# Latent attention plus expert layer: first query heads and masks loaded under the last query blocks, no barrier ahead of attention

### Which function is being tuned?

```python
q_c = _rms_norm(x @ wq_down.T, q_norm_w)
q_nope = (q_c @ wq_up.T).reshape(bs, seq_len, NH, D_NOPE)          # 16 heads of 128
q_pe = (q_c @ wq_rope.T).reshape(bs, seq_len, NH, D_ROPE)          # 16 heads of 64
kv_c = _rms_norm(x @ wkv_down.T, kv_norm_w)                        # rank 512
kv_up = (kv_c @ wkv_up.T).reshape(bs, seq_len, NH, D_NOPE + D_V)
k_rope_shared = (x @ wk_rope.T).reshape(bs, seq_len, 1, D_ROPE)
...  # rotary embedding of q_pe and k_rope_shared
scores = jnp.einsum('bqhd,bkhd->bhqk', q, k) * scale               # causal, 4096 keys
probs = jax.nn.softmax(jnp.where(causal, scores, -jnp.inf))
out = jnp.einsum('bhqk,bkhd->bqhd', probs, v).reshape(bs, seq_len, NH * D_V) @ wo.T
x = _layernorm(x + out)
...  # then a gated MLP of width 8192 plus a routed one of 1024, and a second layernorm
```

### Which lines change?

The barrier between the two stages is taken out; engines wait for single semaphores instead. The buffers for masks, for the first two query heads and for `wkg` move into memory of `qpe`, `tC` and `tD`, which nothing uses any more once the rotary part is done, so they can be loaded while the query blocks still run. At the start of the kernel the first quarter of `wkv` is loaded ahead of the first chunk of the core's own tokens, and the broadcast of `pos` into `rsb` waits until four chunks of latents are done.

```diff
+        qn_sl = [qpe[0][:].bitcast(BF16)[:, i * TOK:(i + 1) * TOK] for i in range(2)]
+        qp_sl = [qpe[1][:].bitcast(BF16)[:, i * TOK:(i + 1) * TOK] for i in range(2)]
+        tri = tC[:].bitcast(BF16)[:, 0:128]
+        wkg = [tD[:].bitcast(BF16)[:, i * TOK:(i + 1) * TOK] for i in range(2)]
...
         def a_sp():
-            syn.dma_start(rsb[:], pos.partition_broadcast(128)).then_inc(p_small, 16)
-            syn.wait_ge(s_freq, 4)
+            syn.wait_ge(p_mm, 4)
+            syn.dma_start(rsb[:], pos.partition_broadcast(128)).then_inc(p_if, 16)
...
-            syn.wait_ge(a_spp, 16 * 32)
-            for i in range(4):
-                syn.wait_ge(a_spn[i], 16 * 2 * NH // 4)
+                if h == 3:
+                    syn.wait_ge(a_spp, 16 * 32)
+                    for i in range(4):
+                        syn.wait_ge(a_spn[i], 16)
+                    for k in range(2):
+                        syn.dma_start(qn_sl[k], qspn[k]).then_inc(c_qn[k], 16)
+                        syn.dma_start(qp_sl[k][0:64, :], qspp[k]).then_inc(c_qp[k], 16)
...
         def a_pool():
-            load_own(0)
             for q in range(4):
                 gps.dma_start(wkv[:, q * 2304:q * 2304 + 2304],
                               wkvh[q]).then_inc(p_wkv[q], 16)
+                if q == 0:
+                    load_own(0)
...
+            gps.wait_ge(a_rp, 4)
+            gps.dma_start(tri, trim).then_inc(c_msk, 16)
+            for i in range(2):
+                gps.dma_start(qp_sl[i][64:128, :], qpm).then_inc(c_msk, 16)
             gps.wait_ge(p_krm, 16)
...
         def a_act(): / a_dve():
-            wait_ge(p_small, 48)
+            wait_ge(p_small, 32)
-            vec.wait_ge(p_if, 64)
+            vec.wait_ge(p_if, 80)
...
-        stage_end()
         stA.close()
...
         def c_sp():
-            for h in range(NH):
+            for i in range(4):
+                syn.wait_ge(a_spn[i], 16 * 2 * NH // 4)
+            for h in range(2, NH):
                 load_q(h)
...
         def c_pe():
             ten.wait_ge(c_msk, 48)
+            ten.wait_ge(a_qe, 2 * NH)
...
         def c_act():
+            for i in range(4):
+                sca.wait_ge(a_spn[i], 16 * 2 * NH // 4)
+            sca.wait_ge(a_qe, 2 * NH)
...
         def c_dve():
+            for i in range(4):
+                vec.wait_ge(a_spn[i], 16 * 2 * NH // 4)
```

More of the change, by code:

```diff
@@ L145, in build_nc @@
         kr_bf = sb("kr_bf", [128, S], BF16, stBC)
+        qpe = [sb("qpe_e", [128, TOK], F32, stBC), sb("qpe_o", [128, TOK], F32, stBC)]
+        tC = sb("tC", [128, TOK], F32, stBC)
+        tD = sb("tD", [128, TOK], I32, stBC)
+        qn_sl = [qpe[0][:].bitcast(BF16)[:, i * TOK:(i + 1) * TOK] for i in range(2)]
+        qp_sl = [qpe[1][:].bitcast(BF16)[:, i * TOK:(i + 1) * TOK] for i in range(2)]
+        tri = tC[:].bitcast(BF16)[:, 0:128]
+        wkg = [tD[:].bitcast(BF16)[:, i * TOK:(i + 1) * TOK] for i in range(2)]
+        c_msk = sem("c_msk")
+        c_qn = [sem(f"c_qn{i}") for i in range(2)]
+        c_qp = [sem(f"c_qp{i}") for i in range(2)]
+        c_wkg = [sem(f"c_wkg{i}") for i in range(2)]
         stA = ExitStack()
@@ L153, in build_nc @@
         rsb = sbA("rsb", [128, TOK], F32)
-        qpe = [sbA("qpe_e", [128, TOK], F32), sbA("qpe_o", [128, TOK], F32)]
-        tC = sbA("tC", [128, TOK], F32)
-        tD = sbA("tD", [128, TOK], I32)
         ifr = sbA("ifr", [128, 32], F32)
@@ L462, in a_act @@
             turned(31)
-            sca.wait_ge(p_small, 48)
+            sca.wait_ge(p_small, 32)
             for g in range(2 * NRC):
@@ L518, in a_dve @@
             second = tables(slice(512, 1024))
-            vec.wait_ge(p_small, 48)
+            vec.wait_ge(p_small, 32)
             vec.wait_ge(p_sin, 2)
@@ L601, in build_nc @@
         VK = [V0] + [sbC(f"VK{i}", [128, S], BF16) for i in range(2)]
-        wkg = [sbC(f"wkgC{i}", [128, NKC * 256], BF16) for i in range(2)]
         def buf(h):
             return 1 + h % 2 if h else 0
-        qn_sl = [sbC(f"qnC{i}", [128, TOK], BF16) for i in range(2)]
-        qp_sl = [sbC(f"qpC{i}", [128, TOK], BF16) for i in range(2)]
         P = [sbC(f"P{i}", [128, 1024], BF16) for i in range(3)]
@@ L611, in build_nc @@
         on = [sbC(f"on{i}", [128, TOK], BF16) for i in range(2)]
-        tri = sbC("tri", [128, 128], BF16)
         acc = [sbC(f"accC{i}", [128, 128], F32) for i in range(2)]
@@ L624, in build_nc @@
         pO = [ps(f"pOC{i}", [128, 512], stC) for i in range(2)]
[L626 to L629, removed]
         c_s = sem("c_s")
@@ L687, in load_q @@
                     syn.wait_ge(c_s, NG * (h - 1))
-                syn.dma_start(qn_sl[h % 2][:], qspn[h]).then_inc(c_qn[h % 2], 16)
+                syn.dma_start(qn_sl[h % 2], qspn[h]).then_inc(c_qn[h % 2], 16)
                 syn.dma_start(qp_sl[h % 2][0:64, :], qspp[h]).then_inc(c_qp[h % 2], 16)
-            for h in range(NH):
+            for i in range(4):
+                syn.wait_ge(a_spn[i], 16 * 2 * NH // 4)
+            for h in range(2, NH):
                 load_q(h)
@@ L697, in load_wkg @@
                     gps.wait_ge(c_b, side_no[h - 2, 15] + 1)
-                gps.dma_start(wkg[h % 2][:].rearrange("p (c o) -> p c o", c=NKC),
+                gps.dma_start(wkg[h % 2].rearrange("p (c o) -> p c o", c=NKC),
                               wku_r[:, :, h * 256:(h + 1) * 256]
                               ).then_inc(c_wkg[h % 2], 16)
-            gps.dma_start(tri[:], trim).then_inc(c_msk, 16)
-            for i in range(2):
-                gps.dma_start(qp_sl[i][64:128, :], qpm).then_inc(c_msk, 16)
             for h in range(1, 4):
@@ L753, in scores @@
                     if b == t - 1:
-                        mm = ten.matmul(dst[:, 0:128], ident[:], tri[:],
+                        mm = ten.matmul(dst[:, 0:128], ident[:], tri,
                                         start=False, stop=True)
```

### What does the profiler show before the change?

The page is one execution under the profiler, slowest core; times in us unless marked ns, Lnnn a source line. Parts: engine busy times, 40 slices in busy tenths (PEclk is TensorE's granted clock), DMA queues, the critical chain, the costliest instruction groups (busy, mean ns, idle before and its releaser), DMA issues.

```text
span 2884.7 us, 49150 instructions; the slowest of 8 cores (2877.9 to 2884.7 us)
## 1 busy us (share of the span) xinstructions
PE 2752.2 (95%) x18296; PEld 1490.9 (52%) x18296; DVE 1347.1 (47%) x2557; ACT 803.2 (28%) x1570; POOL 110.5 (4%) x211
## 2 busy tenths in 40 slices
PE   6999989999999999899999999999999999999997
PEld 4754336667666676544444444444444444444442
DVE  4332427778878778845598430212213030211216
ACT  2434006666666666511300000000000000000002
POOL 1100000000000000000000000000000000000000
PEclk9999999999999999999999999999999999999999
DMA  9744343400101000043556444444444444444412
GB/s 156 127 77 81 81 100 60 83 15 11 20 11 20 11 15 12 2 147 61 123 124 117 73 73 77 82 75 73 75 80 80 74 73 77 82 75 73 74 29 117
DMA packets 50083, 203.24 MB, mean 70 GB/s; under 512 B 5888, under 2 KB 18176, under 8 KB 33408
## 3 DMA queue, kind: packets, MB, share of 16 engines
q0 software_dynamic: 34752, 161.53, 32.3%
q1 hardware_dynamic: 15104, 38.57, 4.0%
HBM read 346.90 MB, written 14.68 MB: 125 GB/s over the span
## 4 chain that ended last, share of the span: by engine, by line
PE 83%; DVE 8%; issue 4%; ACT 3%; DMA 1%; DVEq 0%; SPq 0%; POOL 0%; ACTq 0%; POOLq 0%
PE pg L1086 17%; PE pu L1086 17%; PE pd L1104 16%; PE pkvA L329 4%; PE pd L1068 4%; PE pBC L720 3%; PE pSC L749 3%; PE pTC L782 3%; PE pkvA L382 3%; PE pSC L751 3%; PE pOC L795 3%; PE pkvA L422 3%; DVE nmx L868 2%; PE pBC L728 2%; DVE Pt L878 1%
## 5 line engine op out<-in xcount | busy, mean ns | idle before, releaser
L1086 PE MATMUL pg<-x1T,W 128*128 128x512 bf16 x2304 | 520.8, 379 | 1.7 <-ACT x1T L1120 1.7
L1086 PE MATMUL pu<-x1T,W 128*128 128x512 bf16 x2304 | 520.8, 379 | 0.0
L1104 PE MATMUL pd<-W,OH 128*128 128x512 bf16 x2304 | 500.6, 379 | 5.3 <-DVE xs L1230 5.3
L1245 DVE TENSOR_TENSOR OH<-gs,pu 128x512 bf16<-128x512 bf16 x144 | 99.0, 687 | 737.9 <-PE pu L1086 729.9
L1137 ACT ACTIVATE gs<-pg 128x512 bf16<-128x512 f32 x144 | 86.0, 597 | 1261.5 <-PE pg L1086 1261.4
L868 DVE TENSOR_REDUCE nmx<-pSC 128x1 f32<-128x1024 f32 x320 | 355.7, 1112 | 51.6 <-PE pSC L751 31.4
L836 ACT ACTIVATE P<-pSC,nmx 128x1024 bf16<-128x1024 f32 x320 | 328.5, 1027 | 171.1 <-DVE nmx L868 170.9
L1104 PEld LDWEIGHTS pd<-W,OH 128*128 128x128 bf16 x2304 | 223.9, 98 | 280.5 <-issue 13.5
L1086 PEld LDWEIGHTS pg<-x1T,W 128*128 128x128 bf16 x2304 | 225.3, 98 | 273.2 <-issue 1.9
L1086 PEld LDWEIGHTS pu<-x1T,W 128*128 128x128 bf16 x2304 | 225.4, 98 | 271.6
L1227 DVE TENSOR_TENSOR xs<-xs,pd 128x512 f32<-128x512 f32 x256 | 175.6, 688 | 255.6 <-PE pd L1104 255.6
(11 more groups left out here) (172 smaller groups left out, 2078.6 us busy)
## 6 DMA issues: line engine op xcount, KB each, us to landing
W<-wgu POOLq DMA_DIRECT2D x72, 1024.0 KB, 8.2
W<-wdn POOLq DMA_DIRECT2D x36, 1024.0 KB, 8.2
W<-xz POOLq DMA_DIRECT2D x24, 512.0 KB, 8.5
W<-wo POOLq DMA_DIRECT2D x4, 2048.0 KB, 35.2
xs<-xr SPq DMA_DIRECT2D x8, 1024.0 KB, 16.0
stg<-rw SPq DMA_DIRECT2D x16, 512.0 KB, 5.0
out<-xs SPq DMA_DIRECT2D x8, 1024.0 KB, 4.0
W<-wqd POOLq DMA_DIRECT2D x12, 512.0 KB, 5.9
```

The source lines that it names most:

```text
L1086: mm = ten.matmul(bank[:], gu(gi)[:, o:o + 128], x1T[:, dc * TOK + tt * 512:dc * TOK + tt * 512 + 512], start=(dc == 0), stop=(dc == NDC - 1))
L1104: mm = ten.matmul(pd(n), OH[:, o:o + 128], wd(u)[:, ic * 512:ic * 512 + 512], start=(ic == 0), stop=(ic == 7))
```

### What were the times without the change?

| | |
|---|---|
| time, median of 3 runs (us) | 2888.07 (2885.55 to 3123.02) |
| the profiled execution's own time / its span (us) | 2885.73 / 2884.7 |
| spans of the 8 cores (us) | 2877.9 to 2884.7 |
| TensorE busy | 2752.2 us, 95% of the span |
| VectorE, ScalarE busy | 1347.1 us (47%), 803.2 us (28%) |
| share of TensorE in the chain that ended last | 83% |
| first matmul starts, first score of attention starts (us) | 20.22, 420.66 |

### What did the forecast say?

The prediction took TensorE, busy for 95% of the span, to bound the kernel. Gains of 11.5 us at the stage boundary and 2.5 at the start sum to 14 us, for 2874 us, range 2864 to 2884.

### What happened to the run time?

The kernel needs nearly the same time, 0.45% less.

The time falls from 2887.6 to 2874.6 us: the ratio is 0.9955 with a 95% interval of 0.9940 to 0.9969, 13.0 us less.

What follows compares the result with a forecast made beforehand.

Steps and rivals of the forecast that it cites:

- Both places: The stage boundary and the kernel's start, gaps in TensorE's work; what is taken out there should reach the end.
- would wait only for VectorE's last scaling: At the stage boundary, TensorE waits only for VectorE's last eviction and starts near 411.4 us, where it started at 420.66.
- TensorE would keep its clock: First matmuls after the stage boundary should no longer run at the lower clock; counted within the 11.5 us.
- The barrier was what held the loads back: At the stage boundary, TensorE idled 10.21 us for the mask load that the barrier held back.
- upper bound of 4 us: At the start, moving the broadcast of positions frees about 2.2 us of the DMA engines, at most 4.
- the swap of two loads: At the start, swapping the first two loads gives nothing by itself, since the first matmul needs both.
- The other side: Over the whole kernel, denser work costs TensorE one per cent of clock, 27 us, ending at 2901 us.
- The sum: Over the whole kernel, 11.5 us at the stage boundary plus 2.5 at the start: 14 us or 0.5%.
- boundary term: At the stage boundary, the third group of scores starts near 416.4 us, where it started at 427.87: 11.5 us gained.
- start term: At the kernel's start, moving the broadcast of positions behind other loads gains 2.5 us.

### Why was the prediction right?

The main cause of the 13.0 us is at the boundary between the query blocks and attention: TensorE no longer waits for loads that are issued only after the last query block has been stored. With the boundary part of the change alone the kernel took 2876.9 us, 10.7 us less than before. With the change whole, but the three mask loads alone held back until the last store, it took 2882.3 us: that one wait is 7.7 us. In the kernel before, the wait was 2.9 us longer still (10.7 against 7.8 us on the mean of the cores), as the mask load that ended it took 6.0 us beside the late loads of query heads and weights, and 3.1 us without them.

- *Both places are gaps in TensorE's work, so what is taken out should reach the end.* Right in the main: on the mean of the cores the third row maximum of attention (VectorE's maximum over a group of scores) comes 12.6 us earlier, the end of attention 12.3 and the end of the kernel 11.5.
- *TensorE was bound at this place by a mask load, and would wait only for VectorE's last scaling.* Right: its idle time there went from 10.21 to 1.23 us on the slowest cores.
- *The boundary gives 11.5 us by the third group of scores.* Right in its mechanism and a little too large. On the mean of the cores the third row maximum came 18.8 us after VectorE's last scaling of a query block before and comes 7.7 us after it now, 11.1 us less; from the last query block to the third group of scores, on the slowest core of each kernel, it was 10.65 us less. The term had ScalarE's copy of keys on the path (0.6 us) and left out the first row maximum on VectorE, which takes 1.22 us once the last store has landed; the table load starts only behind that. The third group so started 6.8 us after the last query block, where 5.9 was reckoned.
- *TensorE would keep its clock.* Right: the first 16 matmuls of attention took 6.27 us at a mean granted clock of 0.62 after 10 us of idling, and take 3.77 us at 1.00 after 1.2 us (the levels are 1.2 and 2.4 GHz, and 0.62 is a mean over both). The Trainium skill, in "TensorE: Matmul & The Clock Gate", Part 1, says that the throttled state is the default and activity releases it; the two stretches agree. What this is worth was not forecast apart; on cores that had stopped equally long (3.3 us, at a barrier put back), those that lost clock had the third maximum 0.8 to 1.7 us later.
- *The barrier was what held the loads back.* True, and it held back more than was named. With masks and query heads early and the barrier back, the time was 2882.1 us, since the weights for the next head's keys and values were also issued behind it; with those issued ahead of it too, 2877.5. The barrier's own stop cost 2.4 us by the third maximum. These costs overlap, so they don't add up to the gain.
- *Moving the broadcast of positions frees 2.2 to 4 us at the start; the swap of two loads nothing; 2.5 taken.* Right for the cores that count: TensorE's wait for the first loads ended at 33.0 us on the four late cores before and at 30.4 after, 2.6 us less; on the four early ones it gained under 1 us. With the broadcast alone moved it was 30.1 on the late ones, so the swap adds nothing that can be seen. The spread of this landmark is about 1 us: with the same old loads it was 32.0 in another kernel. For the upper bound of 4 us no working was given. What of it reaches the end is less sure: with the start part alone the time was 2886.1 us, a ratio of 0.9996 with an interval from 0.9986 to 1.0005, in which 2.5 us and nothing both lie. In its trace, attention ended 1.2 us earlier on the mean. The whole change took 2.3 us less than its boundary part alone (2874.6 against 2876.9), which fits, but the two were not measured side by side.
- *The other side: denser work might cost TensorE one per cent of clock, 27 us.* It did not: the granted clock, the median of the four cores of each die, was 0.993 before and 0.995 after.

The sum was 14 us and 13.0 were measured: the boundary term was 0.4 us too large at the third row maximum, and of the start term's 2.5 us 1.6 were left, on the mean of the cores, when VectorE began its last scaling.

### What carries over to other kernels?

Behind a barrier between stages, list the loads that can be issued only after it, on every queue: the last one that the next work needs puts its issue, flight and landing on the path, the others beside it make it slower (6.0 us and not 3.1 here), and TensorE came back at the lower clock after stops of 8 to 11 us. Give their destinations memory that is already dead in the stage before, and let each engine wait only for the semaphore of what it touches; here that took the 18.8 us between VectorE's last scaling and the third row maximum down to 7.7. Where several late loads overlap, taking one away shows the next, so undo them one by one before naming a price for any.

### What did the runs show of the hardware?

*One core of each neighbouring pair starts earlier.* Cores 0 and 1, 2 and 3, 4 and 5, 6 and 7 run the same loads, and in each of the eight kernels one of every pair waited longer for its first loads than the other: in the kernel before 32.7 against 27.8 us for cores 0 and 1, and 32.5 to 33.6 against 27.7 to 28.3 in the other pairs. Which of the two is late changed from run to run, and in one pair of the 32 read the two were only 0.2 us apart. In the kernel before, the DMA of core 0 and then of core 1 in the first 30 us (stretch, its length, TensorE, clock, DMA share, GB/s):

```profile
0.00:10.00 10.00, 0.00 (x0) 1.00 0.57 71
10.00:20.00 10.00, 0.00 (x0) 1.00 0.92 151
20.00:30.00 10.00, 6.23 (x24) 1.00 1.05 176
...
0.00:10.00 10.00, 0.00 (x0) 1.00 0.72 133
10.00:20.00 10.00, 4.16 (x16) 1.00 1.05 191
20.00:30.00 10.00, 6.37 (x26) 1.00 1.04 168
```

Core 0, the late one, moves half as much as core 1 in the first 10 us and catches up in rate, not in bytes. The time is set by the slowest core, so a gain at the start counts as the late cores show it. The Trainium skill's "HBM Reference", Specifications (TRN2), says that the two cores of a pair share one memory domain; that they disturb each other there would fit, but no run here had a core alone, and why it is one and not both stays open.

*A stop of 3.3 us took TensorE's clock down on four cores of eight.* That was with the barrier put back into the changed kernel and all loads early: in the 3.5 us behind the stop core 3 was granted 0.55 of full clock and core 0 the whole of it. In the changed kernel, with a stop of 1.2 us, all eight cores were granted the full clock in the 3.5 us behind it, and the third row maximum came 7.7 us after VectorE's last scaling of a query block on each.

*A load is slower beside others.* The mask load of 128 KB that TensorE waited for took 5.3 to 6.8 us on the eight cores of the kernel before, where loads of query heads and weights were under way beside it, and 3.0 to 3.6 us in the kernel with the masks alone late.

*The switch of ScalarE's tables took 1.28 us and no more:* in the changed kernel the first exponential began at 413.01 us, right behind the load that began at 411.72. The Trainium skill's "ScalarE: Activation LUTs", What ACT_TABLE_LOAD costs, adds a drain of 1.38 us to 1.283; by that, as an estimate, the third group of scores would have begun near 415.7 instead of 414.36 us. The load's length agrees, the drain isn't in this trace.
